# A planner that re-ranks its steps by placing them backwards from the end, in rounds, with other estimated durations

**Profiler page.** The page is one execution under the profiler, slowest core; times in us unless marked ns, Lnnn a source line. Parts: engine busy times, 40 slices in busy tenths (PEclk is TensorE's granted clock), DMA queues, the critical chain, the costliest instruction groups (busy, mean ns, idle before and its releaser), DMA issues.

```text
span 2529.0 us, 43113 instructions
## 1 busy us (share of the span) xinstructions
PE 2397.7 (95%) x15380; PEld 937.7 (37%) x15380; DVE 1780.0 (70%) x4820; ACT 1486.3 (59%) x2654; POOL 1430.0 (57%) x1318
## 2 busy tenths in 40 slices
PE   4899999999999999999999999999999999999997
PEld 2343333333344433333344443333334443333322
DVE  8777677777387777677457867767738677767764
ACT  5545566565655556556655565656665565665663
POOL 2345465675656466476763637557756455656633
PEclk9899999999999999999999999999999999999988
DMA  7213030111133213021122303102114130301001
GB/s 187 67 48 86 22 86 22 35 51 40 47 94 69 60 41 71 18 57 46 32 64 77 92 26 80 38 23 61 36 28 103 45 93 23 87 23 37 24 1 33
DMA packets 224352, 137.46 MB, mean 54 GB/s; under 512 B 146730, under 2 KB 196618, under 8 KB 224138
## 3 DMA queue, kind: packets, MB, share of 16 engines
q1 hardware_dynamic: 222310, 134.65, 20.9%
q10 hardware_dynamic: 1828, 0.07, 0.0%
HBM read 39.69 MB, written 16.78 MB: 22 GB/s over the span
## 4 chain that ended last, share of the span: by engine, by line
PE 60%; DVE 18%; POOL 8%; ACT 5%; issue 5%; DMA 3%; SPq 1%; ACTq 0%; POOLq 0%; DVEq 0%
PE acc L1200 12%; PE acc L1164 9%; PE acc L1184 9%; PE acc L1215 7%; PE acc L1135 7%; PE acc L1136 7%; PE acc L1137 7%; ACT P L845 4%; DVE MP L943 4%; POOL P L721 4%; DVE acc L939 3%; DVE STA L911 2%; DMA XB<-in_L_attn_x_dram 2%; POOL XP L707 1%; PE acc L1188 1%
## 5 line engine op out<-in xcount | busy, mean ns | idle before, releaser
L845 ACT ACTIVATE P<-acc,EX 128x512 f32<-128x512 f32 (+2 forms) x1920 | 1065.1, 638 | 339.5 <-PE acc L1188 182.5
L943 DVE TENSOR_REDUCE MP<-acc 128x1 f32<-128x512 f32 (+1 forms) x1088 | 720.2, 679 | 251.7 <-PE acc L1164 248.7
L721 POOL TENSOR_TENSOR P<-P 128x512 f32<-128x512 f32 x546 | 686.3, 1287 | 96.6 <-ACT P L845 96.3
L1164 PE MATMUL acc<-KST,QST 96*128 96x512 f16 (+10 forms) x2112 | 575.1, 336 | 29.1 <-DVE MP L943 13.1
L939 DVE CUSTOM_DVE_ANT_0 acc<-acc,CB 128x96 f32<-128x96 f32 (+7 forms) x1024 | 449.6, 454 | 192.2 <-PE acc L1164 190.7
L1184 PE MATMUL acc<-QST,KST 98*128 98x512 f16 (+2 forms) x1920 | 555.7, 358 | 19.6 <-DMA QST<-MROW 8.4
L1200 PE MATMUL acc<-P,V 128*32 128x512 f32 (+2 forms) x3840 | 465.6, 557 | 22.5 <-ACT P L845 13.6
L1164 PEld LDWEIGHTS acc<-KST,QST 96*128 96x128 f16 x2112 | 193.0, 98 | 360.1 <-issue 112.0
L726 POOL TENSOR_TENSOR SC<-SC 128x512 f32<-128x512 f32 x64 | 81.3, 1271 | 432.6 <-DVE SC L977 432.5
L1184 PEld LDWEIGHTS acc<-QST,KST 98*128 98x128 f16 x1920 | 179.5, 98 | 376.5 <-issue 147.0
L1215 PE MATMUL acc<-P,ONES 128*32 128x512 f32 (+2 forms) x2688 | 290.4, 516 | 0.7 <-POOL P L721 0.7
(11 more groups left out here) (140 smaller groups left out, 2812.5 us busy)
## 6 DMA issues: line engine op xcount, KB each, us to landing
QST<-QKH SPq DMA_DIRECT2D x128, 128.0 KB, 3.2
XR<-in_L_attn_x_dram SPq DMA_DIRECT2D x60, 256.0 KB, 2.8
out_dram<-XR SPq DMA_DIRECT2D x60, 256.0 KB, 2.1
KST<-QKH SPq DMA_DIRECT2D x128, 96.0 KB, 2.6
XB<-in_L_attn_x_dram SPq DMA_DIRECT2D x48, 252.0 KB
QST<-QKL SPq DMA_DIRECT2D x64, 128.0 KB, 3.3
KST<-QKL SPq DMA_DIRECT2D x64, 96.0 KB, 2.7
XB<-in_L_attn_x_dram SPq DMA_DIRECT2D x20, 256.0 KB, 3.5
```

Of the source, the lines that this page charges most:

```text
L721: e.tensor_tensor(P[:, acc, a, :], P[:, acc, a, :], P[:, buf, a, :], ALU.add).then_inc(g_s, 1)
L845: e.activation(P[:, p_buf[u, g, sb_], a, t0:512], bank(*step)[:, t0:512], ACT.Exp, scale=EX[:, 1:2]).then_inc(a_e, 1)
L943: e.tensor_reduce(maxima(u, g)[:, r, a, ci:ci + 1], bank(*s)[:, 0:n], AX.X, ALU.max).then_inc(v_m, 1)
L1164: i = e.matmul(bank(*s)[:, 0:n], QST[0:96, h, 128 * r:128 * r + 128], KST[0:96, h, c0:c0 + n], start=True, stop=True)
```

**Timings so far.**

| | us |
|---|---|
| median of 3 runs (2527.24 to 2530.47) | 2530.27 |
| the profiled execution's own time | 2530.78 |
| its span | 2529.0 |
| TensorE (PE) matmuls busy | 2397.7 (95%) |
| VectorE (DVE) busy | 1780.0 (70%) |
| ScalarE (ACT) busy | 1486.3 (59%) |
| GpSimd (POOL) busy | 1430.0 (57%) |
| mean granted TensorE clock, share of full speed | 0.983 |

**Task.**

```python
def _layernorm(x, eps=1e-05):
    m = mean(x, axis=-1); v = var(x, axis=-1)
    return (x - m) / sqrt(v + eps)

def attn(x, Wq, bq, Wk, bk, Wv, bv, Wp, bp):
    q, k, v = heads(x @ Wq + bq), heads(x @ Wk + bk), heads(x @ Wv + bv)
    att = einsum('bhtd,bhsd->bhts', q, k) / sqrt(D)
    mask = tril(ones(T, T)) * (arange(T) % 4 != 3)[None, :]
    att = softmax(where(mask == 0, -inf, att))
    return einsum('bhts,bhsd->bhtd', att, v) @ Wp + bp

def ffn(x, W, b, logits, u):
    idx = argmax(log_softmax(logits) - log(-log(u)))
    return x @ W[idx] + b[idx]

x = x + _layernorm(attn(_layernorm(x), ...))          # x: 4 x 2048 x 512, float32
x = x + _layernorm(ffn(_layernorm(x), W, b, logits, u))
```

**Change tried.** The simulation no longer runs once. It runs first with the ranks written by hand; then `backwards` places all steps from the end towards the start, each as late as its users, the engines and the buffers allow, in the order that the last plan gave them, and the places become the ranks of the next forward run. That is done up to five times, and of the up to six plans the one with the shortest estimated length is used. Beside this, estimated durations change: a layer norm's scaling on DVE ("norm") from 455 to 750 ns, the cast of a high half ("high") from 270 and 340 to 400 and 470 ns, and the maximum over n scores ("peak") from 75 + n (and in some cases 40 more) to 72 + 1.04 n ns. No instruction is added, taken away or changed in itself: only the order on each engine, the banks, and the waits that follow from them.

```diff
@@ class Order @@
     LONG = ((15, 20, 26, 27), (40, 40, 31, 35), (51, 51, 41, 42), (63, 57, 46, 58))
     AHEAD, QK, ROW, V, FINISH, EACH = 45, 25, 30, 25, 12, 6
+    SWITCH = 100
     LAG = {"pe": 150, "act": 250, "dve": 220, "gp": 200, "sp": 2600, "hbm": 0}
+    ENGINES = "pe", "act", "dve", "gp", "sp", "hbm"
+    ROUNDS, WINDOW = 5, 30000
     BANKS = 8
     MOST = {"psX": 2, "psW": 2, "psM": 3, "psS": 4, "psO": 2, "psU": 2}
     TURNS = {"open": 1, "SC2": 1, "QKH": 2, "XP0": 1, "XP1": 1, "XTF": 2, "MHL": 2, "MROW": 1,
@@ -71,7 +78,7 @@
     def __init__(self, NB, NJ):
         self.NJ, self.NU = NJ, NB * NJ
         self.P_WAS = p_blocks(NB, NJ)[2]
-        self.steps, self.bank, self.emptier = {}, {}, {}
+        self.steps = {}
         long = [self.LONG[n // 4 % NJ][n % 4] for n in range(4 * self.NU)]
         self.BEGIN = [sum(long[:n]) for n in range(4 * self.NU)]
         self.startup()
@@ -79,8 +86,19 @@
             self.front(u)
             self.attend(u)
             self.finish(u)
-        self.pe, self.act, self.dve, self.gp, self.sp, self.hbm = ([] for _ in range(6))
-        self.run()
+        self.users = {key: [] for key in self.steps}
+        for key, (_, _, needs, _) in self.steps.items():
+            for n in set(needs):
+                self.users[n].append(key)
+        self.rank = {key: step[0] for key, step in self.steps.items()}
+        plans = [self.run()]
+        for _ in range(self.ROUNDS):
+            self.rank = self.backwards()
+            if self.rank is None:
+                break
+            plans.append(self.run())
+        _, lists, self.bank, self.emptier, self.times = min(plans, key=lambda plan: plan[0])
+        self.pe, self.act, self.dve, self.gp, self.sp, self.hbm = (lists[e] for e in self.ENGINES)
 
     def add(self, engine, rank, ns, name, needs=(), takes=()):
         self.steps[engine, *name] = (rank, ns, needs, takes)
@@ -172,7 +190,7 @@
             at = self.place(self.peaks_at(s), -self.QK - self.ROW + self.EACH * r) if u else -95 + r
             add("sp", s - 5 if u else -100 + r / 4, (1100, 1600, 1100, 650)[r], ("load_x", u, r), [("gp", "low", 1, u - 1, r)] if u else [])
             self.moments(0, u, r, at - 1, [("sp", "load_x", u, r)])
-            add("dve", at - 1, 455, ("norm", 0, u, r), [("gp", "rstd", 0, u, r)])
+            add("dve", at - 1, 750, ("norm", 0, u, r), [("gp", "rstd", 0, u, r)])
             self.turn(1, u, r, at, [("dve", "norm", 0, u, r)], used)
         turned = [("sp", "turn", 1, u, r) for r in range(4)]
         for mt in range(4):
@@ -186,7 +204,7 @@
                 used = [("pe", "score", old, mt, 3 * (old % NJ) + 2, a) for a in range(4) if old >= 0]
                 self.project(job, at, n, 575 if which == "k" else 890,
                              turned + used + [("dve", "wlow", 0 if which == "q" else 1, mt)])
-                add("dve", at, 270 if which == "k" else 340, ("high", job), [("act", "evac", job)], [("QKH", ("sp", "spread", job))])
+                add("dve", at, 400 if which == "k" else 470, ("high", job), [("act", "evac", job)], [("QKH", ("sp", "spread", job))])
                 add("gp", at, 870 if which == "k" else 1110, ("rest", job), [("dve", "high", job)])
                 add("sp", at, 1950, ("spread", job), [("gp", "rest", job)])
         for a in range(3):
@@ -208,10 +226,9 @@
             begin = self.peaks_at(s)
             for i, (r, a, ci, n) in enumerate(jobs):
                 at = begin + (s - 0.15 - begin) * i / len(jobs)
-                end = (r, a, ci) == (r, a, len(chunks(384 * j + 96 * (r + 1))) - 1)
                 add("pe", at, n / 2.4, ("peak", u, g, r, a, ci),
                     [("sp", "spread", (w, u, g)) for w in "qk"], [("psM", ("dve", "peak", u, g, r, a, ci))])
-                add("dve", at, 75 + n + 40 * end, ("peak", u, g, r, a, ci), [("pe", "peak", u, g, r, a, ci)]
+                add("dve", at, 72 + 1.04 * n, ("peak", u, g, r, a, ci), [("pe", "peak", u, g, r, a, ci)]
                     + [("dve", "peaks", *divmod(s - 2, 4))] * (s > 1))
             add("dve", s - 0.2, 900, ("peaks", u, g), [("dve", "peak", u, g, r, a, ci) for r, a, ci, _ in jobs],
                 [("MHL", ("pe", "shift", u, g))])
@@ -280,34 +297,29 @@
             self.project(("p", u, r), at - 0.1, 512, 590, [("gp", "olow", u, g) for g in range(4)]
                          + ([("gp", "add_y", u - 1, r)] if u else []))
             self.moments(1, u, r, at, [("act", "evac", ("p", u, r))])
-            add("dve", at, 455, ("norm", 1, u, r), [("gp", "rstd", 1, u, r)])
+            add("dve", at, 750, ("norm", 1, u, r), [("gp", "rstd", 1, u, r)])
             add("gp", at, 1228, ("add_x", u, r), [("dve", "norm", 1, u, r), ("sp", "load_r", u, r)])
             self.moments(2, u, r, at, [("gp", "add_x", u, r)])
-            add("dve", at, 455, ("norm", 2, u, r), [("gp", "rstd", 2, u, r)])
+            add("dve", at, 750, ("norm", 2, u, r), [("gp", "rstd", 2, u, r)])
             self.turn(2, u, r, at, [("dve", "norm", 2, u, r)])
             self.project(("f", u, r), at, 512, 590, [("sp", "turn", 2, u, r), ("dve", "wlow", 4), ("dve", "fold", 2)])
             self.moments(3, u, r, at, [("act", "evac", ("f", u, r))])
-            add("dve", at, 455, ("norm", 3, u, r), [("gp", "rstd", 3, u, r)])
+            add("dve", at, 750, ("norm", 3, u, r), [("gp", "rstd", 3, u, r)])
             add("gp", at, 1228, ("add_y", u, r), [("dve", "norm", 3, u, r)])
             add("sp", at, 650, ("store", u, r), [("gp", "add_y", u, r)])
 
     def run(self):
-        left, users = {}, {}
-        for key, (_, _, needs, _) in self.steps.items():
-            needs = set(needs)
-            left[key] = len(needs)
-            for n in needs:
-                assert n in self.steps, (key, n)
-                users.setdefault(n, []).append(key)
-        lists = {"pe": self.pe, "act": self.act, "dve": self.dve, "gp": self.gp, "sp": self.sp, "hbm": self.hbm}
+
+        left = {key: len(set(step[2])) for key, step in self.steps.items()}
+        lists = {e: [] for e in self.ENGINES}
         ready = {e: [] for e in lists}
         for key, n in left.items():
             if not n:
-                ready[key[0]].append((self.steps[key][0], key))
+                ready[key[0]].append((self.rank[key], key))
         for x in ready.values():
             x.sort(key=lambda y: y[0])
-        turns, through = {t: [] for t in self.TURNS}, {}
-        held = [(None, None)] * self.BANKS
+        turns, through, times = {t: [] for t in self.TURNS}, {}, {}
+        bank, emptier, held = {}, {}, [(None, None)] * self.BANKS
 
         def place(t):
 
@@ -326,7 +338,7 @@
             for e in lists:
                 if not free[e]:
                     continue
-                tiled = e == "pe" and self.pe and self.pe[-1][0] in ("pv", "sum")
+                tiled = e == "pe" and lists[e] and lists[e][-1][0] in ("pv", "sum")
                 for at, (rank, key) in sorted(enumerate(ready[e]),
                                               key=lambda x: tiled and x[1][1][1] not in ("pv", "sum")):
                     _, ns, _, takes = self.steps[key]
@@ -335,14 +347,15 @@
                         for t, until in takes:
                             if t in self.MOST:
                                 b = place(t)
-                                self.bank[key[1:]], self.emptier[key[1:]] = b, held[b][1]
+                                bank[key[1:]], emptier[key[1:]] = b, held[b][1]
                                 held[b] = t, until
                             else:
                                 turns[t].append(until)
                         if e == "pe" and bool(tiled) != (key[1] in ("pv", "sum")):
-                            ns += 100
+                            ns += self.SWITCH
                         lists[e].append(key[1:])
                         free[e] = False
+                        times[key] = now, now + ns
                         events += [(now + ns, key, True), (now + ns + self.LAG[e], key, False)]
                         break
             if not events:
@@ -355,14 +368,84 @@
                     free[key[0]] = True
                 else:
                     through[key] = now
-                for y in users.get(key, ()):
+                for y in self.users[key]:
                     if own != (y[0] == key[0]):
                         continue
                     left[y] -= 1
                     if not left[y]:
-                        ready[y[0]].append((self.steps[y][0], y))
+                        ready[y[0]].append((self.rank[y], y))
                         ready[y[0]].sort(key=lambda z: z[0])
         assert len(through) == len(self.steps)
+        self.times = times
+        return max(end for _, end in times.values()), lists, bank, emptier, times
+
+    def backwards(self):
+        length = max(end for _, end in self.times.values())
+        late = {key: length - end for key, (_, end) in self.times.items()}
```

(62 more changed lines are left out.)

**Predicted.** The prediction took TensorE to set the pace, with only idle time to take back. From 2530 us it subtracted 12 for waits in the middle and 2 for the ends, giving 2516 us, range 2492 to 2542.

**Effect.** The edit saved 2.9% of the run time.

| | before | after |
|---|---|---|
| median, us | 2530.37 | 2455.24 |
| lowest to highest of 4 runs, us | 2527.24 to 2532.96 | 2449.55 to 2464.1 |
| ratio, 95% interval | | 0.9707 [0.9676, 0.9738] |
| span of the profiled execution, us | 2529.0 | 2453.8 |
| PE busy, us | 2397.7 | 2320.5 |

What follows compares the result with a forecast made beforehand.

Steps and rivals of the forecast that it cites:

- the direction: Whole kernel: faster by over 0.2% at chance 0.62, within 0.2% at 0.14, slower by over 0.2% at 0.24.
- faults of the order: Many short TensorE waits in the middle, said to come from the order, which is what the rounds work on.
- can take back only idle time, or gain and lose a little in how well neighbouring products overlap: On TensorE: since no instruction is removed, only idle time (73 us in the middle, 33 and 12 at the ends) is recoverable.
- the way to the slower side: On TensorE: more alternation of tiled and full products, or running closer to suppliers, adds half a per cent busy time; about 2541 us.
- the waits in the middle: TensorE, 60 to 2400 us: a third of 29.1 us named waits and as much of 44 us others go; net 12 us.
- the ends: Start (loads, weight scales, first norm) and end (last unit's norms and transposes): re-ranking gains 1 to 4 us together, 2 us booked.
- The corrected estimates point the same way: On VectorE: the norm's scaling, planned with 455 ns, takes 757, so the old plan put VectorE's maxima too early.

**Why the prediction of 2516 us missed 2455 us.**

**Main cause of the outcome.** The kernel became 75.1 us faster because the rounds re-ranked the steps, in two parts of like size: fewer switches and fewer late starts on TensorE. A switch is a change between tiled products (pv and sum, four heads side by side) and full ones, 968 before and 586 after. A late start is what the distance between the starts of two neighbouring steps has beyond its steady length and a switch. Switches cost 100.6 us before and 60.5 after, and late starts 213.5 and 179.2, while the steady work stayed at 2186.5 and 2186.2. That the first part is real was shown by parting 212 groups of the new order (the last tiled step and the full step behind it changed places) and changing nothing else: 424 more switches cost 33.5 us (42.1 us of busy time). That re-ranking gains without fewer switches was shown by rounds without any preference for groups: 498 switches more than before, and still 53.5 us faster, at 2476.8. The new durations without the rounds gave 2530.2, nothing; the rounds with the old durations gave 2473.8.

**Right: the direction, and that faults of the order are what the rounds mend.** Forecast was faster, with a chance of 0.62. The reason given for it, idle time of TensorE taken back, did not come true, so as far as that reason goes the direction was luck.

**Wrong: the change "can take back only idle time, or gain and lose a little in how well neighbouring products overlap".** This is the step that failed. The prediction took PE's busy time of 2397.7 us as nearly fixed, put no term for it into the sum, and looked for the gain in the 131 us of idle time; it expected 14 us of them back. Idle time came out at 133.3 us and busy time at 2320.5, 77.2 lower. Busy time ends at a modelled end: a 512-column product is shown 0.38 us long while the next can follow after 0.215, so the cost of a switch (0.104 us) and the first 0.17 us of each wait lie inside it.

**Wrong in sign: the way to the slower side.** The prediction named the alternation between tiled and full products as the risk, which would raise the busy time by half a per cent. The right quantity was looked at from the wrong side: the planner, before and after, counts 100 ns for a switch, which the trace confirms (0.104 us), and prefers to stay in the tiles. In its plans (with the new durations) this preference takes away only 68 of 1028 switches with the ranks written by hand, and 880 of 1466 with those from the rounds, so it is the new ranks that let it group.

**Partly right: the waits in the middle.** The prediction expected a third of 29.1 us in three kinds of waits (for VectorE's maxima, for exponentials, one single wait) to go, and as much of the other 44 us, less what new orders bring: 12 us. Idle time between the first 60 us and the last 129 us before (124 after) fell by 2 us only, from 73 to 71. Over the whole trace the waits for exponentials at pv fell from 13.6 us in 39 to 3.2 in 6, more than that; those that peaks and scores have for VectorE's long maxima grew from 13.3 us in 36 to 42.3 in 36. With exponentials shortened (167 us less of ScalarE's busy time) the kernel before gained only 16 us; late starts behind ScalarE fell by 26.5 us, and those behind the other suppliers rose by 17.3. Waits by name are not a sum of separate costs.

**Missed: the ends.** A gain of 1 to 4 us was expected at both together. The first 60 us have 38 us of idle time instead of 33, the last stretch (29 us before, 24 after) 10 instead of 12: no gain by idle time.

**"The corrected estimates point the same way" was right only together with the rounds.** The prediction took the norm's scaling, planned with 455 ns and taking 757, for a fault that the new durations mend. With the old estimates the rounds reached 2473.8 us, 18.5 more than with the new ones; with the new estimates alone there was no gain.

**Where the planner's own gain went.** It estimated 2528.7 us for the old ranks with the new durations (measured 2530.2) and 2377.8 for the plan used (measured 2455.2): of 151 us promised half came. One thing that it doesn't know, a block between VectorE and GpSimd, is shown in the last section. What the rest is stays open, as does which engine's results are behind the gain in late starts.

**What to carry to other kernels.**

When an engine is 95% busy and its ends are modelled, compare the starts of neighbouring instructions, by kind of neighbour: here 100 us of switches and 78 us of late starts stood where the profile shows no idle time or under 0.15 us, and a change of order took 77 us out of "busy" while the idle time stayed. Count the switches between tiled and full products in the planned order before costing a change of order; here each was worth 0.08 to 0.10 us. And do not book a wait under the engine that ended it last: when it goes, the next supplier takes a part.

**What the runs showed of the hardware beyond that.**

A VectorE instruction that multiplies 16 columns, in the step that turns a head group's maxima into the shift, took up to 7.8 us in the kernel after. This line in the kernel before and in the kernel after (least, median, greatest ns):

```profile
L954 DVE TENSOR_SCALAR MHL<-MX x64: 174/175/1266, 60.5 to 2444.1; 128x16 f16<-128x16 f32 x64
```

```profile
L1037 DVE TENSOR_SCALAR MHL<-MX x64: 174/188/7803, 81.4 to 2370.1; 128x16 f16<-128x16 f32 x64
```

VectorE and GpSimd around the longest one, timelines of the kernel after (start us, us):

```profile
1146.41 0.20 DVE L1032 TENSOR_REDUCE MX<-MP 128x16 f32<-128x48 f32 x1
1146.65 7.80 DVE L1037 TENSOR_SCALAR MHL<-MX 128x16 f16<-128x16 f32 x1
1154.48 0.17 DVE L1039 SCALAR_TENSOR_TENSOR MHL<-MX,MHL 128x16 f16<-128x16 f32 x1
1154.58 0.54 DVE L1005 TENSOR_SCALAR XB<-XB,MV,RR 128x512 f32<-128x512 f32 x1
1155.03 0.68 DVE L1026 TENSOR_REDUCE MP<-acc 128x1 f32<-128x512 f32 x1
```

```profile
1146.05 3.71 POOL L804 TENSOR_TENSOR P<-P 128x512 f32<-128x512 f32 x3
1149.72 1.25 POOL L823 TENSOR_TENSOR XR<-XR,YX 128x512 f32<-128x512 f32 x1
1150.94 1.25 POOL L804 TENSOR_TENSOR P<-P 128x512 f32<-128x512 f32 x1
1152.16 1.14 POOL L813 TENSOR_TENSOR OTL<-SC,OTH 128x512 f16<-128x512 f32 x1
1153.27 1.14 POOL L795 TENSOR_TENSOR QKL<-SC,QKH 128x512 f16<-128x512 f32 x1
```

The VectorE instruction begins while GpSimd is at work and ends when GpSimd's unbroken row of seven instructions does (1154.41), not after the first of them. The reduction at 1146.41, beside the same GpSimd work, took 0.20 us. It is not always a whole row. The same instruction elsewhere in the kernel after, again inside an unbroken row of GpSimd:

```profile
392.88 1.25 DVE L1037 TENSOR_SCALAR MHL<-MX 128x16 f16<-128x16 f32 x1
```

```profile
391.59 7.41 POOL L804 TENSOR_TENSOR P<-P 128x512 f32<-128x512 f32 x6
```

Here it ended at 394.13 and GpSimd's row went on. Five of the 64 took over 3 us, and each of these ended at the end of a GpSimd instruction, with three to seven of them passed; what decides between one and many is open. The Trainium skill, "SBUF — State Buffer", section "SBUF: two separate sides", says that a VectorE instruction in a two-port mode, or with two inputs in SBUF, shares a pair of ports with GpSimd under an exclusive lock, that the holder keeps it for its instruction, and that the other blocks fully. The trace agrees on the full block; it differs in that the block could last over several of GpSimd's instructions. TensorE's next step waited for the maximum at 1155.03, which stands behind the blocked instruction on VectorE:

```profile
1148.88 0.24 PE L1271 MATMUL acc<-CB 128*128 128x176 bf16 x1
1155.77 0.61 PE L1267 MATMUL acc<-QST,KST 98*128 98x512 f16 x1 [6.66 <-DVE MP L1026]
1156.17 0.35 PE L1271 MATMUL acc<-CB 128*128 128x176 bf16 x1
```

The clock was lower after it as well, by the stretches around it (stretch, its length, busy PE, PEld, DVE, ACT and POOL in us with instructions in brackets, granted clock, DMA share, GB/s):

```profile
1130.00:1149.00 19.00, 18.84 (x111) 5.97 (x111) 15.57 (x31) 13.77 (x23) 19.00 (x17) 1.00 0.00 1
1149.10:1155.70 6.60, 0.02 (x1) 0.00 (x0) 6.57 (x5) 0.93 (x2) 5.31 (x5) 0.86 0.24 81
1155.80:1160.00 4.20, 4.20 (x18) 1.30 (x22) 1.66 (x4) 0.89 (x2) 0.00 (x0) 0.50 0.34 84
```

The granted clock went to half (1.2 of 2.4 GHz) after PE had been idle, and the next 512-column product took 0.61 us instead of 0.38. Over the 64 instructions the mean of this line is 934 ns after against 313 before, 40 of the 90.5 us by which VectorE's busy time rose. No run here removed it, so what it costs the kernel after is not measured.
